# Transformer layers in one kernel: scores ahead of the last MLP unit, the MLP's second product in three f32r passes, key sums by a block of ones

## The chip, the cores and the metric

One core of one Trainium2 chip. The metric is the device time of one execution in microseconds, the median of three runs. PE is TensorE, PEld its weight loads, DVE VectorE, ACT ScalarE, POOL GpSimd, SP SyncE, whose queue issues the transfers.

## The reference

Two samples of 288 tokens of 192 channels pass a stack of blocks. 256 of the tokens come from a patch tokenizer with two layers of linear attention, 32 are text. Behind them stand an attention block without softmax, a mixture of 8 experts, 8 ordinary transformer layers and a second mixture of 8 experts. What the change touches is

```python
def _l1_normalize(t):                       # the attention block: q and k, over the tokens
    denom = jnp.maximum(jnp.sum(jnp.abs(t), axis=-2, keepdims=True), EPS)
    return t / denom
kv = jnp.einsum('bhnd,bhne->bhde', k, v)
out = jnp.einsum('bhnd,bhde->bhne', q, kv)

for l in range(8):                          # the transformer layers, 12 heads of 16, all float32
    out = out + _msa(_layernorm(out, ln1_g[l], ln1_b[l]), qw[l], qb[l], kw[l], kb[l], vw[l], vb[l])
    h = _layernorm(out, ln2_g[l], ln2_b[l])
    h = jax.nn.gelu(h @ w1[l].T + b1[l], approximate=False)     # 192 -> 768
    out = out + (h @ w2[l].T + b2[l])                           # 768 -> 192
```

## The kernel before

The five stages follow each other: tokenizer, attention, first mixture (`mix_*`), layers (`layers_*`), second mixture (`mix2_*`). Each engine has a function per stage, and the engines meet by semaphores, so the order of the calls in a function is the order on that engine.

**The layers.** A batch is one sample: 3 tiles of 96 tokens. The two batches are half a layer apart. `half(s, b, n, mlp_of, project_of)` is one step of the loop for every engine: batch b's attention in layer n, and beside it, for the other batch o, first the MLP of layer `mlp_of` and then the norm, queries and keys of layer `project_of`. `body(n)` is two halves, and the loop runs 7 times; `begin` and `end` hold the rest: 16 halves, 15 of them with an MLP beside them, and one MLP alone (`mlp`). Each engine's class overrides the calls that concern it; the rest are empty. In `half`:

- 18 row steps u (`row`, L1689): two score products each, of which VectorE takes the row maxima (L1962). Beside them for o: u=0 the last weighting of v (`weigh`, L1730), `collect` (the copy of PSUM to `oT`, L1967, on VectorE), `turn_back` (L1737), `merge` (L1972 to L1976: reciprocal, product, addition to the residual R), `norm` (VectorE's statistics, GpSimd's power at L1880 and L1882), `apply`, `turn` (L1653 on TensorE, L1800 on ScalarE, which writes `xT`; GpSimd adds the bias row to R, L1889). u=6 to 11: `up`, one product of 192 by 128 columns per step (L714), then ScalarE's gelu (L1840) into `hidT`. u=13 to 17 and one step behind: `down` (L1773), half of a token tile's second product in each of six units; VectorE adds a finished tile to R (L1987).
- `shift` (L1700, L1820, and the transfer at L1595) turns the row maxima of six heads into a row of `qk_stack`.
- 9 score steps k: `scores` (L1716) for step k+1, `exps` (two exponentials, L1833), `weigh` of step k. Beside them for o: `apply`, the turn at k = QUERY_AT - 2 = 1, `input_parts`, `query` (L1666) and `split` at k = 3 to 5, and `stack`: SyncE's three transfers of `qk_parts` to `qk_stack` for six heads (L1590). The next half's first row product waits for the first three.

A float32 product is two records on TensorE in the profile, an f32r product one. `hidT` and `w2` are float32. The first mixture's products are f32r already: each operand is split into a high part (rounded to f32r by ScalarE) and a low part (the rest, by VectorE), and three products are added; its down product (L1035) takes 128x96 weights and 192 columns.

SyncE loads `w2` for the next layer at the end of `body`, once the second batch has finished its down products.

**The attention block.** `attn_tensor` writes out TensorE's order: keys and values of five tiles (L714), `context(0)` (k by v, L772), `sums(0)` (L782: the sums of |k| over the tokens, three products of one column per 128 and per 64 channels), the sixth tile, `fold(0)` (L790), `context(1)`, `sums(1)`, outputs 0 and 1, `fold(1)`, outputs 2 to 5. VectorE masks the context to its heads (`mask`), and turns the sums into a scale per channel (`scales`, reciprocal, product with q's scale); ScalarE applies it when it copies the folded weights (`a_fold`, L832).

## Time and profile before

| what | us |
|---|---|
| median of 3 runs | 1092.85 (1086.31, 1092.85, 1099.14) |
| the profiled execution itself | 1074.25 |
| its span | 1072.3 |
| TensorE busy | 1016.4 |
| VectorE busy | 699.5 |
| ScalarE busy | 557.8 |
| GpSimd busy | 81.2 |
| mean granted clock | 0.985 |

The span is from the first to the last instruction of the profiled execution. A busy time is the union of an engine's instructions; overlapping weight loads are counted apart. The layers fill the stretch from about 275 to 921 us.

### The profile page before, as it was taken

The numbers are of one execution on the slowest core, as the hardware profiler recorded it, in microseconds if no ns is written. First come the engines' busy times: TensorE is split into PE (matmuls) and PEld (weight loads), VectorE is DVE, ScalarE is ACT, GpSimd is POOL, SyncE is SP. The second block draws the span as 40 slices with busy tenths as digits, with TensorE's granted clock in tenths as the row PEclk, the third lists the DMA queues.
The fourth block names the chain that finished last, engine by engine and source line by source line (L and its number), as shares of the span: only waits on it lengthen the run. The fifth ranks groups of instructions, "written<-read, shape, count | busy, mean of one in ns | idle before, by whom it ended". The sixth has DMA issues, their size and how long they took to land.

```text
span 1072.3 us, 19736 instructions
## 1 busy us (share of the span) xinstructions
PE 1016.4 (95%) x7123; PEld 794.0 (74%) x7123; DVE 699.5 (65%) x1688; ACT 557.8 (52%) x1016; POOL 81.2 (8%) x144
## 2 busy tenths in 40 slices
PE   6999999999899999999999999999999998999998
PEld 3778679999757756766766766766775775899997
DVE  0866647766866666666666666666676665586874
ACT  0543425663266466456455555556546555766562
POOL 1011010000010010100100100001001001000000
PEclk9999958999999999999999999999999999999999
DMA  9300012221221041032032041031031020432200
GB/s 353 104 2 1 1 30 82 88 87 43 62 59 34 19 106 50 1 105 50 1 105 50 1 105 50 1 105 50 7 99 50 26 71 2 136 100 69 75 1 17
DMA packets 36079, 64.19 MB, mean 60 GB/s; under 512 B 7128, under 2 KB 22016, under 8 KB 35264
## 3 DMA queue, kind: packets, MB, share of 16 engines
q1 hardware_dynamic: 36032, 63.55, 20.7%
q8 instruction: 31, 0.51, 0.2%
q14 instruction: 16, 0.13, 0.0%
HBM read 41.19 MB, written 0.44 MB: 39 GB/s over the span
## 4 chain that ended last, share of the span: by engine, by line
PE 81%; DVE 10%; ACT 5%; issue 2%; DMA 1%; POOL 0%; SPq 0%; ACTq 0%; DVEq 0%
PE bank L714 12%; PE bank L968 11%; PE bank L1716 10%; PE bank L1773 9%; PE bank L1730 8%; PE bank L1689 5%; PE bank L1035 4%; PE bank L2300 3%; DVE minus_max L1962 3%; PE bank L1666 3%; PE bank L1653 2%; PE bank L328 2%; PE bank L2301 1%; PE bank L1737 1%; ACT xT L1800 1%
## 5 line engine op out<-in xcount | busy, mean ns | idle before, releaser
L1962 DVE TENSOR_REDUCE minus_max<-bank 96x2 fp32r<-96x576 f32 x288 | 211.1, 749 | 89.2 <-PE bank L1689 88.0
L1833 ACT ACTIVATE probs<-bank 96x576 f32<-96x576 f32 x288 | 170.4, 643 | 54.8 <-PE bank L1716 51.6
L1689 PE MATMUL bank<-qk_stack 127*96 127x288 f32 x576 | 158.5, 360 | 3.8 <-DMA qk_stack<-qk_parts 1.5
L1716 PE MATMUL bank<-qk_stack 128*96 128x288 f32 x576 | 123.4, 322 | 9.5 <-ACT probs L1833 7.9
L1716 PEld LDWEIGHTS bank<-qk_stack 128*96 128x96 f32 x576 | 73.4, 161 | 72.1 <-ACT probs L1833 64.5
L714 PE MATMUL bank<-xT,w 128*128 128x288 f32 x384 | 109.5, 409 | 5.9 <-ACT xT L1800 5.9
L1689 PEld LDWEIGHTS bank<-qk_stack 127*96 127x96 f32 x576 | 83.5, 163 | 41.4 <-issue 14.8
L1773 PE MATMUL bank<-w,hidT 128*96 128x192 f32 x576 | 110.1, 328 | 0.2 <-ACT hidT L1840 0.2
L1730 PE MATMUL bank<-probs,v_ext 128*32 128x288 f32 x1152 | 99.7, 418 | 0.4 <-ACT probs L1833 0.4
L1773 PEld LDWEIGHTS bank<-w,hidT 128*96 128x96 f32 x576 | 89.2, 163 | 3.2 <-issue 2.1
L1840 ACT ACTIVATE hidT<-bank,m_cols 128x288 f32<-128x288 f32 x96 | 48.0, 500 | 79.6 <-PE bank L714 79.6
L714 PEld LDWEIGHTS bank<-xT,w 128*128 128x128 f32 x384 | 67.1, 189 | 20.6 <-issue 5.8
L968 PE MATMUL bank<-xA_parts,gate_up_parts 128*128 128x288 f32 x288 | 55.9, 303 | 0.8 <-ACT mid L2401 0.8
L1820 ACT ACTIVATE shift_rows<-bank 6x288 fp32r<-6x288 f32 x32 | 12.5, 391 | 77.5 <-PE bank L1700 77.5
L2415 ACT ACTIVATE mid<-bank,b_cols 128x576 f32<-128x576 f32 (+1 forms) x49 | 31.9, 665 | 40.2 <-PE bank L968 40.0
L2477 DVE TENSOR_TENSOR hid_low<-mid,hid_high 128x576 fp32r<-128x576 f32 (+1 forms) x61 | 37.0, 628 | 21.6 <-ACT hid_high L2395 21.2
L1824 ACT ACTIVATE v_ext<-bank 96x192 f32<-96x192 f32 x48 | 15.7, 326 | 67.3 <-PE bank L1677 67.1
L1955 DVE SCALAR_TENSOR_TENSOR qk_parts<-bank,p_cols,qk_parts 96x288 fp32r<-96x288 f32 x64 | 30.0, 509 | 26.0 <-ACT qk_parts L1815 25.3
L1880 POOL TENSOR_TENSOR veps<-mv,eps 128x3 f32<-128x3 f32 x31 | 6.0, 195 | 539.3 <-DVE mv L1923 539.3
L968 PEld LDWEIGHTS bank<-xA_parts,gate_up_parts 128*128 128x128 f32 x288 | 45.0, 195 | 1.0 <-ACT mid L2401 1.0
L1987 DVE TENSOR_TENSOR R<-R,bank 96x192 f32<-96x192 f32 x48 | 16.8, 351 | 41.2 <-PE bank L1773 41.2
L1730 PEld LDWEIGHTS bank<-probs,v_ext 128*32 128x32 f32 x1152 | 22.6, 108 | 28.1 <-issue 18.5
(345 smaller groups left out, 1919.0 us busy)
## 6 DMA issues: line engine op xcount, KB each, us to landing
qk_stack<-qk_parts SPq DMA_DIRECT2D x96, 216.0 KB, 3.6
w<-in_w SPq DMA_DIRECT2D x12, 576.0 KB, 5.0
w<-in_w_a SPq DMA_DIRECT2D x12, 384.0 KB, 4.5
patches<-in_patches SPq DMA_DIRECT2D x4, 1024.0 KB, 10.0
gate_up_w<-in_gate_up_a SPq DMA_DIRECT2D x8, 384.0 KB, 3.3
gate_up_w<-in_gate_up_b SPq DMA_DIRECT2D x16, 192.0 KB, 3.8
w<-in_w_b SPq DMA_DIRECT2D x16, 192.0 KB, 4.6
down_w<-in_down SPq DMA_DIRECT2D x8, 288.0 KB, 3.1
```

What stands on the lines that cost most here:

```text
L714: last = nc.tensor.matmul(out_ap, lhs(c), rhs(c), start=(c == 0), stop=(c == 1))
L968: last = nc.tensor.matmul(out_ap, w, x, start=(k == 0), stop=(k == len(passes) - 1))
L1035: last = nc.tensor.matmul(bank[0:TILE, 6 + i % 2, 0:D], hid_of(e)[:, x * F1C + c, b, tokens], down_of(e)[:, w, c, :], start=(c == 0 and x ...
L1666: last = nc.tensor.matmul(bank[0:HALF, SIDE + which, 0:TOK], qk_w_parts[:, w, c, which * HALF:(which + 1) * HALF], pT_parts[:, x, c, :], s ...
L1689: last = nc.tensor.matmul(bank[0:TILE, 2 * (u % 2) + r, 0:TOK], qk_stack[0:SHIFT_ROW, b, 2 * g + r, 0, j * TILE:(j + 1) * TILE], qk_stack[ ...
L1716: last = nc.tensor.matmul(bank[0:TILE, 2 * (u % 2) + r, 0:TOK], qk_stack[:, b, 2 * g + r, 1, t * TILE:(t + 1) * TILE], qk_stack[:, b, 2 * ...
L1730: last = nc.tensor.matmul(bank[32 * r:32 * r + 32, 4 + quad % 2, 0:TOK], v_ext[:, b * NT + t, 4 * quad + r, :], probs[:, (2 * k + r // 2) ...
L1773: last = nc.tensor.matmul(bank[0:TILE, SIDE + j % 2, 0:D], hidT[:, c, j * TILE:(j + 1) * TILE], w2[:, c, :], start=(c == 0), stop=(c == ML ...
L1833: nc.scalar.activation(probs[0:TILE, u % 4, :, :], bank[0:TILE, 2 * (u % 2):2 * (u % 2) + 2, 0:TOK], ACT.Exp, scale=float(DH) ** -0.5).the ...
L1840: nc.scalar.activation(hidT[:, m, :], bank[:, SIDE + m % 2, 0:TOK], ACT.Gelu, bias=m_cols[:, M_B1 + m:M_B1 + m + 1]).then_inc(gelu_ready[b ...
L1962: nc.vector.tensor_reduce(minus_max[:, j, 2 * g:2 * g + 2], bank[0:TILE, 2 * (u % 2):2 * (u % 2) + 2, 0:TOK], AX.X, ALU.max, negate=True). ...
L2477: nc.vector.tensor_tensor(hid2_low[:, m, b, :], mid2[:, m, b, :], hid2_high[:, m, b, :].bitcast(F32), ALU.subtract).then_inc(hid2_lo, 1)
```

## The change

Three sets of edits:

1. *Order.* In `half` the first `scores` stand ahead of the MLP's last down unit. QUERY_AT goes from 3 to 4: turn, queries, splits and stack of the other batch come one score step later, and the first `collect` ahead of the turn. The last quad's `collect` goes from VectorE to ScalarE. `up` waits for the two halves of `xT` one by one.
2. *Second product.* `w2` is split into `w2_high` (ScalarE, two copies, into the space of `down_parts`) and `w2_low` (GpSimd, two subtractions, into `hid_parts`), once per layer, in the half whose MLP is batch 0's. ScalarE does each gelu twice, into `hid_new` (float32) and `hid_high` (f32r); GpSimd subtracts the two into `hidT`. `down` runs three f32r passes: high by high, high by low, low by high. `w2` is loaded one half earlier.
3. *Attention.* `sums` multiplies a block of ones with |k|, so that the sums stand in every partition, 192 columns wide; `scales` makes `a_krec` of them (reciprocal and head mask) and `mask` multiplies the context with it. `a_fold` then needs q's scale alone. Sums come ahead of the context, scales ahead of the mask, and three outputs ahead of `fold(1)`.

```diff
             def sums(b):
                 pe.wait_ge(tv_copied, T_SUM + NT + 1)
                 pe.wait_ge(a_kabs_ready, (b + 1) * NT)
-                for m in range(2):
-                    n = CH[m]
-                    for j in range(NT):
-                        last = nc.tensor.matmul(bank[0:n, SUMS + b, m:m + 1], a_kabs[:, b * NT + j, m * 128:m * 128 + n],
-                                                ones[0:TILE, 0:1], start=(j == 0), stop=(j == NT - 1))
+                for j in range(NT):
+                    last = nc.tensor.matmul(bank[:, SUMS + b, 0:D], ones[0:TILE, 0:128], a_kabs[:, b * NT + j, :],
+                                            start=(j == 0), stop=(j == NT - 1))
...
             def scales(b):
+
                 dve.wait_ge(tk_turned, T_SUM + b + 1)
+                step(nc.vector.tensor_scalar(a_krec[:, b, :], bank[:, SUMS + b, 0:D], 1e-12, None, ALU.max))
+                step(nc.vector.reciprocal(a_krec[:, b, :], a_krec[:, b, :]))
                 for m in range(2):
                     n = CH[m]
...
+                    step(nc.vector.tensor_tensor(a_krec[0:n, b, m * 128:m * 128 + n], a_krec[0:n, b, m * 128:m * 128 + n],
+                                                 head16[0:n, 0:n], ALU.mult))
...
-        QUERY_AT = 3
+        QUERY_AT = 4
...
             s.shift(b, n, 1)
+            s.scores(b, n, 0)
             if mlp_of is not None:
                 for k in range(ROWS - DOWN_AT, DOWNS):
                     s.down(o, mlp_of, k)
             if project_of is not None:
                 s.norm(o, project_of, 0)
-            s.scores(b, n, 0)
...
+                def load_down(self, n):
+                    sp.wait_ge(mlp_low, PER_LOW * n + LOW + 2)
                     load_w2(sp, n + 1)
...
                 def up(self, b, n, m):
                     if m == 0:
                         pe.wait_ge(w1_in, n * 32 + 32)
-                        pe.wait_ge(xT_up[b], 2 * n + 2)
                     if m >= 2:
                         pe.wait_ge(gelu_ready[b], n * MLPC + m - 1)
...
+                    for c in range(2):
+                        if m == 0:
+                            pe.wait_ge(xT_up[b], 2 * n + c + 1)
...
+                    per = 3 * MLPC // 2
+                    for q in range(second * per, (second + 1) * per):
+                        p, c = divmod(q, MLPC)
+                        if j == 0 and p == 0 and c == MLPC - 1:
+                            pe.wait_ge(gelu_ready[b], n * MLPC + MLPC)
+                        if j == 0 and p == 1 and c == 0:
+                            pe.wait_ge(mlp_low, PER_LOW * n + LOW + 2)
+                        if j == 0 and p == 2:
+                            pe.wait_ge(mlp_low, low_by(b, n, c))
+                        x = hidT[:, c, tokens] if p == 2 else hid_high(c)[:, tokens]
+                        last = nc.tensor.matmul(bank[0:TILE, SIDE + j % 2, 0:D], x, (w2_low if p == 1 else w2_high)[:, c, :],
+                                                start=(q == 0), stop=(q == 2 * per - 1))
...
+                def collect(self, b, n, o):
+                    if o < QUADS - 1:
+                        return
+                    act.wait_ge(pv_done[b], n * STEPS + STEPS)
+                    nc.scalar.activation(oT[:, o % 2, :], bank[:, 4 + o % 2, 0:TOK], ACT.Copy).then_inc(o_copied[b], 1)
...
-                    nc.scalar.activation(hidT[:, m, :], bank[:, SIDE + m % 2, 0:TOK], ACT.Gelu,
-                                         bias=m_cols[:, M_B1 + m:M_B1 + m + 1]).then_inc(gelu_ready[b], 1)
+                    if m >= 2:
+                        act.wait_ge(mlp_low, low_by(b, n, m - 2))
+                    for to in (hid_new[:, m % 2, :], hid_high(m)):
+                        last = nc.scalar.activation(to, bank[:, SIDE + m % 2, 0:TOK], ACT.Gelu, bias=m_cols[:, M_B1 + m:M_B1 + m + 1])
+                    last.then_inc(gelu_ready[b], 1)
...
+                def down_weights(self, n, part):
+                    if part == 0:
+                        act.wait_ge(w2_in, n * 16 + 16)
+                        for c in (slice(0, MLPC // 2), slice(MLPC // 2, MLPC)):
+                            nc.scalar.activation(w2_high[:, c, :], w2[:, c, :], ACT.Copy).then_inc(w2_split, 1)
...
+                def down_weights(self, n, part):
+                    c = slice(part * MLPC // 2, (part + 1) * MLPC // 2)
+                    pool.wait_ge(w2_split, 2 * n + SPLIT + part + 1)
+                    nc.gpsimd.tensor_tensor(w2_low[:, c, :], w2[:, c, :], w2_high[:, c, :].bitcast(F32), ALU.subtract).then_inc(mlp_low, 1)
+
+                def up(self, b, n, m):
+                    pool.wait_ge(gelu_ready[b], n * MLPC + m + 1)
+                    nc.gpsimd.tensor_tensor(hidT[:, m, :], hid_new[:, m % 2, :], hid_high(m).bitcast(F32),
+                                            ALU.subtract).then_inc(mlp_low, 1)
```

The order on TensorE at the end of a half's row steps, in the loop: the last row product, two down units (in f32 three products each), the turn of the maxima (L1700, L1726), the first scores (L1716, L1742). Before:

```order
L1689 MATMUL bank<-qk_stack 96x288 x2
L1773 MATMUL bank<-w,hidT 96x192 x3
L1700 MATMUL bank<-ident_r,minus_max 6x96 x3
L1773 MATMUL bank<-w,hidT 96x192 x3
L1716 MATMUL bank<-qk_stack 96x288 x8
L1730 MATMUL bank<-probs,v_ext 32x288 x4
```

And now, where `down_parts` is `w2_high`, `hid_parts` `w2_low`, and `hid_top`, `xA_parts` and `xB_parts` hold the high parts of the gelu:

```order
L1715 MATMUL bank<-qk_stack 96x288 x2
L1812 MATMUL bank<-down_parts,hid_top 96x192 x3
L1812 MATMUL bank<-down_parts,xA_parts 96x192 x2
L1812 MATMUL bank<-down_parts,xB_parts 96x192
L1812 MATMUL bank<-hid_parts,hid_top 96x192 x3
L1726 MATMUL bank<-ident_r,minus_max 6x96 x3
L1735 ISA
L1742 MATMUL bank<-qk_stack 96x288 x4
L1812 MATMUL bank<-hid_parts,xA_parts 96x192 x2
L1812 MATMUL bank<-hid_parts,xB_parts 96x192
L1812 MATMUL bank<-down_parts,hidT 96x192 x6
L1742 MATMUL bank<-qk_stack 96x288 x4
```

The last unit has moved behind the first four score products, and a unit is nine products.

The order on GpSimd in the first half of `body`, from the power for the MLP's norm on. Before:

```order
L1880 TENSOR_TENSOR veps<-mv,eps 128x3
L1882 TENSOR_TENSOR rstd<-veps,minus_half 128x3
L1886 ISA
L1887 ISA
L1889 TENSOR_TENSOR R<-R,m_row 96x576
```

Now, with the two parts of `w2_low` (L1949) around it:

```order
L1949 TENSOR_TENSOR hid_parts<-w,down_parts 128x576
L1934 TENSOR_TENSOR veps<-mv,eps 128x3
L1936 TENSOR_TENSOR rstd<-veps,minus_half 128x3
L1940 ISA
L1941 ISA
L1943 TENSOR_TENSOR R<-R,m_row 96x576
L1948 REGISTER_ALU
L1949 TENSOR_TENSOR hid_parts<-w,down_parts 128x576
L1952 REGISTER_ALU
L1953 TENSOR_TENSOR hidT<-hid_new,hid_top 128x288
```

The first part stands ahead of the norm's power, the second behind the bias row, and then the six subtractions of the up steps.

The order on TensorE in the attention block, before and after in one piece: the key sums (L782, now L781) and the context of batch 0 (L772, now L773):

```order
-L714 MATMUL bank<-a_w,xT 96x384 x10
-L772 MATMUL bank<-a_kv 128x128 x3
-L772 MATMUL bank<-a_kv 64x64 x3
-L782 MATMUL bank<-ones,a_kabs 128x1 x3
-L782 MATMUL bank<-ones,a_kabs 64x1 x3
...
+L715 MATMUL bank<-a_w,xT 96x384 x10
+L781 MATMUL bank<-a_kabs,ones 128x192 x3
+L773 MATMUL bank<-a_kv 128x128 x3
+L773 MATMUL bank<-a_kv 64x64 x3
```

Six products of one column are three of 192 and stand ahead of the context.

## Rows read from the trace of the kernel before

**Rows 1.** Page, its head: busy time of each engine; granted clock in 40 slices.

```profile
PE 1016.4 (95%) x7123; PEld 794.0 (74%) x7123; DVE 699.5 (65%) x1688; ACT 557.8 (52%) x1016; POOL 81.2 (8%) x144
...
PEclk9999958999999999999999999999999999999999
```

**Rows 2.** Page: the chain that ended last, by engine.

```profile
PE 81%; DVE 10%; ACT 5%; issue 2%; DMA 1%; POOL 0%; SPq 0%; ACTq 0%; DVEq 0%
```

**Rows 3.** Chain that ended last, in order of time: start us, us, what.

```profile
531.41 0.66 ACT probs L1833
...
546.51 0.49 PE bank L1689 x2
...
600.57 0.97 PE bank L714 x4
...
607.41 0.98 PE bank L1773 x6
608.62 1.01 PE bank L1773 x6
609.64 0.28 PE bank L1716 x2
609.94 0.66 ACT probs L1833
...
611.68 0.62 PE bank L1730 x8
...
613.00 0.62 PE bank L1730 x8
```

**Rows 4.** Groups by line and shape: busy us, mean ns, idle before us and its releaser.

```profile
L1716 PE MATMUL bank<-qk_stack 128*96 128x288 f32 x576 | 123.4, 322 | 9.5 <-ACT probs L1833 7.9
L714 PE MATMUL bank<-xT,w 128*128 128x288 f32 x384 | 109.5, 409 | 5.9 <-ACT xT L1800 5.9
...
L1840 ACT ACTIVATE hidT<-bank,m_cols 128x288 f32<-128x288 f32 x96 | 48.0, 500 | 79.6 <-PE bank L714 79.6
...
L1889 POOL TENSOR_TENSOR R<-R,m_row 96x576 f32<-96x576 f32 x16 | 22.6, 1410 | 17.7 <-DVE xn L1929 17.7
```

**Rows 5.** Stretches: us, busy of PE, PEld, DVE, ACT, POOL, clock, DMA share, GB/s.

```profile
136.00:138.00 2.00, 2.00 (x12) 1.30 (x11) 0.85 (x6) 0.00 (x0) 0.00 (x0) 0.63 0.93 283
...
166.00:168.00 2.00, 2.00 (x13) 2.00 (x12) 0.45 (x1) 0.65 (x1) 0.00 (x0) 0.69 0.02 6
```

**Rows 6.** Timeline of TensorE, one down product of the mixture: start us, us, operation.

```profile
253.55 5.12 PE L1035 MATMUL bank<-down_parts,hid_parts 128*96 128x192 f32 x54
...
258.50 0.59 PE L968 MATMUL bank<-xA_parts,gate_up_parts_b 128*128 128x288 f32 x3
```

**Rows 7.** Timeline of VectorE and GpSimd at the start of a half.

```profile
627.97 0.35 DVE L1976 TENSOR_TENSOR R<-R,o_tmp 96x192 f32<-96x192 f32 x1
...
629.65 0.19 POOL L1880 TENSOR_TENSOR veps<-mv,eps 128x3 f32<-128x3 f32 x1 [17.16 <-DVE mv L1923]
```

**Rows 8.** Timeline: GpSimd's 128x3 addition, first alone, then beside VectorE subtractions.

```profile
886.92 0.19 POOL L2176 TENSOR_TENSOR veps<-mv,eps 128x3 f32<-128x3 f32 x1 [18.05 <-DVE mv L2004]
...
922.84 0.42 POOL L2176 TENSOR_TENSOR veps<-mv,eps 128x3 f32<-128x3 f32 x1 [14.52 <-DVE mv L2004]
```

**Rows 9.** Timeline and source line: loads of qk_stack.

```profile
539.83 4.39 SPq L1590 DMA_DIRECT2D qk_stack<-qk_parts  x6
...
DMA to landing us min/median/max: 2.9/3.6/4.9
```

**Rows 10.** Timeline of TensorE in attention; groups: VectorE's reciprocals.

```profile
135.35 1.27 PE L782 MATMUL bank<-ones,a_kabs 96*128 96x1 f32 x12
...
136.55 3.60 PE L714 MATMUL bank<-a_fold,a_qT 128*96 128x192 f32 x8
...
L1972 DVE RECIPROCAL o_rec<-bank 96x12 f32<-96x12 f32 x48 | 10.9, 226 | 13.4 <-PE bank L1737 13.4
...
L568 DVE RECIPROCAL tq_sum<-tq_max 128x8 f32<-128x8 f32 x8 | 1.6, 203 | 0.3
```

72 lines of the change are left out of this document (44 added, 28 removed).

## Prediction

> **What bounds the kernel now.** I read the page first. Its first part gives TensorE 1016.4 us of the 1072.3 us span; its clock row is full except for two slices in the attention block [rows 1]. The chain that ended last is 81% TensorE and 10% VectorE [rows 2]. So a change pays where TensorE has less to do, where it waits, or where its clock falls.
>
> Next I read the chain in order of time over two halves of the layer loop. The same step, the first exponential of a half, stands at 531.41 and, two halves on, at 609.94 us [rows 3], so a half lasts 39.27 us. There are 16 halves, and 15 carry another batch's MLP; one MLP stands alone at the end. At a half's end the chain reads: last piece of the second product (608.62, 1.01 us), first scores (609.64, a pair of them 0.28 us), 0.66 us on an exponential, and only at 611.68 the first weighting by v; the next weighting comes 1.32 us later, which is a step of this stage [rows 3]. TensorE is idle there: the group of score products has 9.5 us of idle time before it, 7.9 of them for the exponentials [rows 4].
>
> Last I read stretches. From 136.5 us to about 167 us the granted clock is 0.50, the 1.2 GHz level, though TensorE is busy 2.00 of every 2.00 us before and after it falls [rows 5].
>
> **The change part by part.**
>
> *Second product in three f32r passes (T1).* Now six records of the f32 product take 0.98 us on the chain (607.41) [rows 3], 0.163 each. The mixture's down product has the new form exactly, f32r, 128x96 weights, 192 columns: 54 of them start at 253.55 and the next product at 258.50 [rows 6], 0.092 us each. A unit of three f32 products becomes nine f32r ones: 0.83 us for 0.98, gain 0.15. Five of six units in a half stand between row products on the chain: 0.75. Against it: the turn of the row maxima waits for the last reduction, and now hangs some 0.13 us on it, because the unit that hid it is shorter. Gain 0.6 per half.
>
> *Scores ahead of the last unit (T2).* The first scores now stand before the sixth unit. From the first scores to the first weighting is 609.64 to 611.68, 2.04 us [rows 3], set by exponentials of 0.66 us and not by TensorE. The unit of 0.83 us fits into its gaps, so the whole unit leaves the chain: 0.98. The row norm of the other batch starts some 0.35 us later, but its turn moves from step 1 to step 2 (one step is 1.32 us), so it stays hidden.
>
> *First chunk of the up product as soon as its half of xT is there (T3).* TensorE's idle time before the up products is 5.9 us in 16 places [rows 4], 0.37 each, and that is all that can come back, since a row product fills the rest. I take 0.30.
>
> *What is added beside the chain.* ScalarE does every gelu twice, 0.50 us each [rows 4]: up to 1.0 us per up unit, where an up unit and the row product beside it take 0.97 + 0.28 = 1.25 us [rows 3]. GpSimd's subtraction of 128x288: no such row; its addition of 96x576 takes 1.41 us [rows 4]. Half the columns should be half of that, 0.7; at worst the full 1.41. The ring gelu, subtraction, next gelu but one has two units, 2.5 us, for 1.0 + 1.41 + some 0.2 of signals = 2.6, so even the worst costs 0.1 us a pair. I take 0.7 and no cost. The last quad's copy goes from VectorE to ScalarE, which has just ended its exponentials; the chain has a copy of the same 288 columns before and after: nothing, or some 0.1 either way.
>
> *Split of w2, once per layer.* ScalarE copies 576 columns twice (as long as an exponential of 576, 0.66 each, in its idle time), GpSimd subtracts 576 columns twice, about 1.4 us each as the addition in [rows 4]. The first would run from about 627.4 to 628.9. VectorE's addition of R and o_tmp, both in SBUF, stands at 627.97, and GpSimd's own norm work at 629.65 [rows 7]. So GpSimd is free in time by 0.7 us, but the two engines meet. Ends: nothing, or VectorE waits to 628.9, 0.9 us, in 8 halves: 0 to 7.2 us. The nearest rows: GpSimd's 128x3 addition took 0.19 us alone and 0.42 us beside VectorE subtractions with two SBUF operands [rows 8]. It more than doubled, so there is a price; I take 3 us in all. By the Trainium skill ("SBUF — State Buffer", section "Who interferes with whom") a VectorE instruction with two SBUF inputs and a GpSimd one that reads SBUF exclude each other for a whole instruction: it would be the 7.2 us. The row is of tiny instructions and decides neither.
>
> *Queries one step later (T4).* Of the six loads issued from 539.83 to 544.22 the third completes the first six heads; it starts about 1.4 us in and lands 3.6 us later (at most 4.9): 544.8. The next half's first row product stands at 546.51 [rows 9], 1.7 us of cover. With the queries one step (1.32 us) later the cover falls to about 0.4; against the slowest landing it is minus 0.9. Ends: 0 and 15 x 0.9 = 13.5 us; most landings lie at the median, so 0.1 each, 1.5 us.
>
> Layers: 15 x (0.6 + 0.98 + 0.3) = 28.2. The lone MLP: 6 units of 0.15 and 0.3 give 1.2. Minus 3, minus 1.5: 24.9, say **25 us**.
>
> *Attention's key sums (T5).* Now 12 records with one column, in 1.27 us, twice [rows 10]; new, 3 f32 products of 192 columns, 6 x 0.163 = 0.98. VectorE's scales grow from 128x1 to 128x192. Its reciprocal takes 203 ns for 8 elements and 226 for 12 [rows 10]: some 5.7 ns an element, or 1.25 us for 192; if that slope is an accident of PSUM and SBUF operands it is 0.35, as the addition of 192 columns in [rows 7]. With the clamp and two masks that is 1.2 to 2.2 us per batch, and now mask, fold and output wait for it. For batch 0 the last value product (about 1.3 us) and the context products cover it; for batch 1 three outputs do. The new order exposes about 0.6 us before output 3. Net of the work alone: between -1 and +2 us, I take 0.
>
> *The clock.* It fell at 136.5 us, right behind the second group of one-column products (135.35, 1.27 us) [rows 5, 10], with no idle time. Ahead stood products of 96 rows and then those with hardly a column. After it eight output records of 192 columns took 3.60 us, 0.45 each, against 0.163 at the full clock. At full speed 24 records would take 3.9 us for some 10.8. Three things can happen. It falls as before: 0. It holds past the outputs and falls in the turns and router products that follow, again products with few columns: 7 us. It holds throughout: 7, and half of the 5 us of mixture work before 167, and part of the turns: 13. The new sums fill the array, so I take the middle, **7 us**. By the Trainium skill ("TensorE: Matmul & The Clock Gate", section "HAM oscillation") what lowers the clock is an idle gap of TensorE; by that the sums cannot matter and this term is 0. The stretch does not agree [rows 5]: it fell at 2.00 us busy of 2.00.
>
> The sum is made against the profiled execution, 1074.25 us (span 1072.3 and 2 around it); the median of the runs is 1092.85, 18.6 higher, and none of the three is below 1086. I carry the gain over as it is: 1092.85 - 25 - 7 = 1060.9, **1061**.
>
> **The rivals.**
> 1. *The clock falls as before.* For: the products of 96 rows and the transposes stay. 1092.85 - 25 = 1068. Against: the rows just before the fall.
> 2. *The clock holds throughout.* 1092.85 - 25 - 13 = 1055. Against: router products of 8 columns and turns of 96 come next.
> 3. *GpSimd holds VectorE in the w2 split.* The full 7.2 us in place of 3: 1065. This is also what the skill's rule gives.
> 4. *The half is not TensorE's after the change.* The first row product waits 0.9 us for the stack, and in the exponential stage ScalarE's two exponentials a step are the bound, so T2 gives only TensorE's idle time, 7.9 / 16 = 0.49. Then a half gains 0.6 + 0.49 + 0.3 - 0.9 = 0.49: 15 x 0.49 + 1.2 - 3 = 5.6, with half of the clock's 7 about 9: 1084. For: two exponentials of up to 0.66 against a step of 1.32.
> 5. *Slower: GpSimd's subtraction sets the up stage.* The ring allows 2.5 - 1.0 - 0.2 = 1.3 us for it. Each further microsecond costs 3 us a half (three pairs), 45 us over 15 halves. From 2.01 us (0.71 over, 32 us) the change loses. At 2.2 us (0.9 over, 41 us) it is 1102. Against: 1.41 us is the measured time of twice the columns, though of 96 rows and with one operand repeated.
>
> **How the numbers follow.** Forecast 0.27; rival 1 0.24, rival 2 0.16, rival 3 0.12, rival 4 0.14, rival 5 0.07. The likeliest is the forecast, 1061. The range must hold eight tenths: from 1047 (clock holds, split and stack cost nothing: 1092.85 - 29.4 - 13 is 1050, less 3 for the runs' spread) to 1085 (just beyond rival 4); rival 5 and some of the ends lie outside. A measurement of this kernel can tell about 1% (10.9 us), bounds 1082 and 1104. Faster: the first four, 0.79, and a little of rival 4, 0.80. Same: most of rival 4 and some of 5, 0.14. Slower 0.06.
>
> **What would show it.** In the profile after: the down unit at 0.83 us on the chain and nine f32r records for six; between first scores and first weighting no idle time of TensorE, with the unit in it; a half of 37.4 to 37.8 us where it was 39.3; gelu groups of 192 records; GpSimd's 128x288 near 0.7 us; VectorE's 96x192 addition still 0.35 us beside the split; a granted clock of 1.00 at 137 to 145 us. Wrong would be: a half above 38.5, with TensorE idle before the first row product (rival 4) or before up products behind gelu (rival 5); a clock of 0.50 from 137 on takes out the 7 us.

## The result and the profile after

| | before | after |
|---|---|---|
| median (4 executions each) | 1089.58 us | 1036.55 us |
| all | 1081.86, 1086.31, 1092.85, 1099.14 | 1035.80, 1036.48, 1036.62, 1036.96 |
| profiled execution, its span, mean clock | 1074.25, 1072.3, 0.985 | 1036.48, 1034.7, 0.997 |

Ratio 0.9535, 95% interval 0.9474 to 0.9596: faster by 53 us. I had predicted 1061 and a range from 1047 to 1085; the measured time lies 24 us under the forecast and 10 us under the range. On the profiled executions the gain is 37.8 us, where I had forecast 31.9; the other 15 us are on the medians alone. Executions of the kernel before differ by the clock that TensorE is granted, by up to 40 us in time, so below I list them one by one where a ratio hides it.

The head of the page after, and its clock row:

```profile
PE 982.7 (95%) x7399; PEld 771.5 (75%) x7399; DVE 697.4 (67%) x1668; ACT 611.4 (59%) x1144; POOL 180.7 (17%) x256
...
PEclk9999999999999999999999999999999999999999
...
PE 76%; DVE 15%; issue 3%; ACT 3%; DMA 2%; POOL 0%; SPq 0%; ACTq 0%; DVEq 0%
```

TensorE is busy 33.7 us less; the notch in the clock row of [rows 1] is gone, GpSimd has more than twice its work, and VectorE's share of the chain rose from 10% [rows 2] to 15%. Groups by shape (busy us, mean ns, idle before and its releaser):

```profile
L1715 PE MATMUL bank<-qk_stack 127*96 127x288 f32 x576 | 151.9, 347 | 8.8 <-DVE minus_max L2026 6.0 <-DMA qk_stack<-qk_parts 1.5
L1790 PE MATMUL bank<-xT,w 128*128 128x288 f32 x384 | 111.0, 413 | 0.1
L1742 PE MATMUL bank<-qk_stack 128*96 128x288 f32 x576 | 115.5, 315 | 1.0 <-ACT probs L1872 0.8
L1888 ACT ACTIVATE hid_new<-bank,m_cols 128x288 f32<-128x288 f32 x96 | 48.1, 502 | 44.2 <-PE bank L1790 44.0
L1953 POOL TENSOR_TENSOR hidT<-hid_new,hid_top 128x288 fp32r<-128x288 f32 x48 | 38.3, 799 | 35.1 <-ACT hid_top L1888 35.0
L1692 PE MATMUL bank<-pT_parts,qk_w_parts 128*96 128x288 f32 x192 | 31.7, 300 | 4.9 <-DVE pT_parts L2012 4.1 <-DVE qk_parts L2019 0.8
L2042 DVE TENSOR_TENSOR R<-R,o_tmp 96x192 f32<-96x192 f32 x48 | 22.1, 460 | 1.7
```

Against [rows 4]: TensorE's idle time before scores fell from 9.5 to 1.0 us, before up products from 5.9 to 0.1. Two waits are new: 6.0 us of row products for the row maxima, 4.1 us of queries for `pT_parts`. The end of a half in the chain that ended last (start us, us, what), beside [rows 3]:

```profile
505.51 0.81 PE bank L1812 x9
506.32 0.27 PE bank L1715 x2
506.58 0.81 PE bank L1812 x9
507.39 0.28 PE bank L1715 x2
...
508.58 0.30 PE bank L1726 x3
508.88 0.67 PE bank L1742 x4
509.55 0.80 PE bank L1812 x9
510.35 0.71 PE bank L1742 x4
511.06 0.62 PE bank L1756 x8
```

A down unit is nine records and 0.81 us. The sixth now lies between scores: from the first scores to the first weighting it is 2.18 us with the unit in it and no wait, where it was 2.04 us without the unit. Stretches (us, busy of PE, PEld, DVE, ACT, POOL, clock, DMA share, GB/s), beside [rows 5], and the one short fall that this execution has:

```profile
136.00:138.00 2.00, 2.00 (x9) 0.99 (x9) 1.79 (x7) 0.00 (x0) 0.00 (x0) 1.00 0.77 244
166.00:168.00 2.00, 1.98 (x19) 1.80 (x18) 2.00 (x7) 2.00 (x1) 0.00 (x0) 1.00 0.00 0
305.80:309.20 3.40, 3.40 (x10) 2.58 (x11) 1.74 (x3) 1.44 (x4) 1.99 (x2) 0.50 0.01 3
```

Where the 37.6 us of span went, by two marks: the first exponential of the layers starts at 282.6 us (296.1 before, 13.5 less), from it to the last one it is 580.4 us (603.7 before, 23.3 less), and from there to the end 171.7 (172.5 before, 0.8 less).

### The profile page after: what moved, and what is told of

Read it like the earlier page. It is cut to its first block, busy times and chain, and to the rows that moved or that the text cites. A ratio compares the mean times of both kernels' runs of the same rounds, so it can differ in the third digit from the quotient of the medians.

```text
span 1034.7 us, 20740 instructions
## 1 busy us (share of the span) xinstructions
PE 982.7 (95%) x7399; PEld 771.5 (75%) x7399; DVE 697.4 (67%) x1668; ACT 611.4 (59%) x1144; POOL 180.7 (17%) x256
## 4 chain that ended last, share of the span: by engine, by line
PE 76%; DVE 15%; issue 3%; ACT 3%; DMA 2%; POOL 0%; SPq 0%; ACTq 0%; DVEq 0%
PE bank L968 10%; PE bank L1790 9%; PE bank L1742 8%; PE bank L1756 8%; PE bank L1715 7%; PE bank L1812 6%; DVE minus_max L2026 4%; PE bank L1035 4%; PE bank L2366 3%; PE bank L1692 3%; PE bank L1679 2%; PE bank L715 2%; PE bank L328 2%; PE bank L2367 1%; DVE R L2042 1%
## 5 line engine op out<-in xcount | busy, mean ns | idle before, releaser
L1715 PE MATMUL bank<-qk_stack 127*96 127x288 f32 x576 | 151.9, 347 | 8.8 <-DVE minus_max L2026 6.0
L1742 PE MATMUL bank<-qk_stack 128*96 128x288 f32 x576 | 115.5, 315 | 1.0 <-ACT probs L1872 0.8
L1715 PEld LDWEIGHTS bank<-qk_stack 127*96 127x96 f32 x576 | 79.4, 163 | 47.3 <-DVE minus_max L2026 17.3
L1742 PEld LDWEIGHTS bank<-qk_stack 128*96 128x96 f32 x576 | 72.4, 161 | 55.1 <-ACT probs L1872 38.4
L1888 ACT ACTIVATE hid_new<-bank,m_cols 128x288 f32<-128x288 f32 x96 | 48.1, 502 | 44.2 <-PE bank L1790 44.0
L2481 ACT ACTIVATE mid<-bank,b_cols 128x576 f32<-128x576 f32 (+1 forms) x49 | 31.9, 667 | 40.2 <-PE bank L968 40.0
L1953 POOL TENSOR_TENSOR hidT<-hid_new,hid_top 128x288 fp32r<-128x288 f32 x48 | 38.3, 799 | 35.1 <-ACT hid_top L1888 35.0
L1993 DVE TENSOR_SCALAR xn<-R,mv,rstd 96x192 f32<-96x192 f32 x93 | 29.6, 372 | 20.0 <-POOL rstd L1936 20.0
L1949 POOL TENSOR_TENSOR hid_parts<-w,down_parts 128x576 fp32r<-128x576 f32 x16 | 22.9, 1431 | 110.6 <-ACT down_parts L1897 110.6
L968 PE MATMUL bank<-xB_parts,gate_up_parts 128*128 128x288 f32 x192 | 41.0, 295 | 0.0
```

The costliest lines, as they stand in the source:

```text
L968: last = nc.tensor.matmul(out_ap, w, x, start=(k == 0), stop=(k == len(passes) - 1))
L1715: last = nc.tensor.matmul(bank[0:TILE, 2 * (u % 2) + r, 0:TOK], qk_stack[0:SHIFT_ROW, b, 2 * g + r, 0, j * TILE:(j + 1) * TILE], qk_stack[ ...
L1742: last = nc.tensor.matmul(bank[0:TILE, 2 * (u % 2) + r, 0:TOK], qk_stack[:, b, 2 * g + r, 1, t * TILE:(t + 1) * TILE], qk_stack[:, b, 2 * ...
L1888: last = nc.scalar.activation(to, bank[:, SIDE + m % 2, 0:TOK], ACT.Gelu, bias=m_cols[:, M_B1 + m:M_B1 + m + 1])
L1953: nc.gpsimd.tensor_tensor(hidT[:, m, :], hid_new[:, m % 2, :], hid_high(m).bitcast(F32), ALU.subtract).then_inc(mlp_low, 1)
```

## The experiments

Each ran beside the kernel before. For the layer loop I use the lengths of the halves, from the first exponential of one to that of the next: they agree within 0.1 us from one half to the next but one, and a fall of the clock sticks out of them. Halves alternate between two lengths; the split of w2 stands in those of the first column. The table has the lengths of halves without a fall, in us, and TensorE's waits (total between 300 and 870 us of the span, named by what is waited for). An indented kernel is named by what it adds to the one above without indent; "back" means that this wait of the kernel before is there again:

```
kernel                                      halves        mean   waits of TensorE in the loop
before                                      39.0  39.5    39.25  probs 6.6, xT 5.6, xn 7.8
 attention + scores first                   39.2  39.6    39.4   xT 5.6, xn 16.9
 attention + scores first + turn later      39.2  39.5    39.35  xT 5.6, xn 7.8, oT 13.8
 attention + the three moves                38.2  38.5    38.35  xT 5.6, xn 7.8, pT_parts 3.6
 attention + whole order set (f32 product)  37.7  38.0    37.85  xn 7.8, pT_parts 3.6
after                                       37.8  37.3    37.55  minus_max 5.8, xn 9.2, pT_parts 3.6
 after, split of w2 spread                  37.4  37.3    37.35  xn 9.1, pT_parts 3.6
 after, xT as a whole again                 38.2  37.8    38.0   xT back, 5.6
 after, scores back                         38.5  38.0    38.25  probs back, 7.1
 after, turn and queries back               (40.2) 38.2          xn 16.0
```

In brackets stands a length that has a fall in it.

### TensorE's clock

**The kernel before, unchanged (before_again, before_look).** No edit.

> The kernel before, unchanged. The gain in the profiled executions is 37.8 us (1074.25 to 1036.48), on the medians 53. Theory A: the missing 15 us are TensorE's clock too: executions of this kernel differ in how long the clock stays low, and its profiled one was a lucky one. Then time and granted clock go together over its executions: 1074 at 0.985, some 1090 at 0.965 to 0.975, 1099 at 0.96 or less, with most of the loss behind the profiled 31 us at half speed. Theory B: the spread of 17 us has another source (transfers, the start of the program): then all executions list 0.983 to 0.987, whatever their time.

Measured: 12 executions from 1060.35 (clock 0.999) to 1096.13 (0.965). With those that ran beside the other experiments and the first four there are 84 executions of this kernel, from 1060.35 to 1099.95; 35 lie under 1065 and 47 above 1070. Time goes with the clock: 0.999 is 1060.4 to 1061.3 (24 executions), 0.996 is 1063.7 to 1064.5, 0.976 is 1083.6 to 1085.5, 0.965 is 1096.1 to 1097.1. Theory A holds and B falls. Also new: the execution that was profiled here (1063.94 us, clock 0.996) has no fall in the attention block; its granted clock is 1.00 from 136 to 138 and from 166 to 168 us. So the long fall of [rows 5] isn't there each time.

> The kernel before, one more look, for the place of its low executions (22 of 35 so far above 1070, 1085 the commonest; a fall in the attention block explains 13.5 of the 25 us above its lowest). If it falls in such an execution: theory E has, beside or in place of the long fall at 136, short falls of 3.4 us in the layer loop, whole numbers of halves apart, each some 1.6 us; the rival has one longer fall at another place, as in the mixture's end.

Measured: 1093.15 us at a mean clock of 0.968, so the profile fell in an execution with a low clock. Stretches of it:

```profile
137.20:167.90 30.70, 30.70 (x129) 23.13 (x129) 14.77 (x56) 10.30 (x19) 4.80 (x12) 0.50 0.10 31
...
437.00:441.00 4.00, 2.88 (x17) 1.82 (x18) 3.93 (x8) 3.13 (x6) 2.46 (x3) 1.00 0.00 0
441.00:444.40 3.40, 3.40 (x9) 2.50 (x9) 1.05 (x2) 0.50 (x1) 0.00 (x0) 0.50 0.00 0
444.40:448.00 3.60, 3.60 (x19) 2.86 (x19) 1.81 (x3) 1.51 (x3) 0.00 (x0) 1.00 0.00 0
478.00:482.00 4.00, 3.12 (x18) 1.90 (x19) 3.92 (x8) 3.12 (x6) 2.45 (x3) 1.00 0.25 61
482.00:485.40 3.40, 3.40 (x10) 2.49 (x9) 1.04 (x2) 0.50 (x1) 0.00 (x0) 0.50 0.00 0
```

The long fall is there, and 11 short ones (mostly one per half, 41.0 us apart), all at one place: 1.2 to 1.5 us behind the end of the last transpose of the second norm's turn, for ten of them as the first up products begin. TensorE was busy 2.9 to 3.1 of the 4.0 us ahead of those ten, and no single idle stretch in there is longer than 0.6 us. A half with one is 41.2 for 39.5, or 40.7 for 39.0: 1.7 us each. 11 x 1.7 and the 13.5 of the long one are 32.2; 1093.15 - 1060.4 is 32.8, so these falls account for this execution. A short one in each of 15 halves and the long one would be 39.0 us by the same prices, an estimate; the highest execution of this kernel lies 39.6 above the lowest.

**Attention edit alone (att_alone, att_alone_look), and the changed kernel without it (no_att).** The third set of the diff, alone or undone.

> Before with the attention edit alone. Theory A: this edit takes the whole of the clock's loss away, also in the executions that are slower than the profiled one: profiled execution 1061 (1074.25 - 13.5), all timed ones within 3 us of it, a clock of 0.995 or more, so 0.974 of the median of before. Theory B: the edit is worth its 13.5 us and the spread stays: a median of 1076 (0.988) and executions 10 to 20 us apart. Third: it needs the order set as well, then the clock falls again elsewhere and the profiled execution stays at 1074.

> The changed kernel with the attention block of before: order set and second product in three passes alone. Theory A: profiled execution about 1050 (1036.5 + 13.5), and the timed ones above it and spread over 15 us as those of before, median about 1065 (0.978 of before), clocks 0.965 to 0.985. Theory B: about 1050 in all executions. In both the layer loop is 24 us shorter than before, from the first exponential to the end.

Measured: att_alone 1061.39 to 1083.36 (12 executions, median 1074.94, ratio 1.0022, interval 0.9974 to 1.0071): both theories wrong. Lowest against lowest, the edit costs 1.0 us (1061.4 against 1060.4). It doesn't end the spread, which is 22 us where the 35 executions of before on that chip have 37. That fits a long fall that is gone and short ones that stay (22 us would be 13 of them), but it is not shown, since neither profile of this kernel fell in such an execution. no_att: 1036.74, 1037.00, 1037.06, 1038.80, 1046.86, 1052.18. Again neither: its lowest executions are within 1 us of those of the whole change, and what is left of the spread is up to 15 us, about the size of the long fall.

> Before with the attention edit alone, one more look, for the place of its low executions (7 of 12 were at 1073 to 1083, 12 to 22 us above the lowest, with the sums of 192 columns in place). If the profile falls in such an execution: either the granted clock is 0.50 in the attention block again (130 to 170 us), then the sums' columns do not hold it, or it is low elsewhere, in the layer loop, behind stretches with gaps (scores and exponentials), and the attention edit does hold its own place.

Measured: 1061.82 at 0.999, the granted clock 1.00 at 136 to 138 and 166 to 168 us. This execution has no fall, so it couldn't decide.

**One-column sums at the new places (sums_narrow).**

```diff
-                    last = nc.tensor.matmul(bank[:, SUMS + b, 0:D], ones[0:TILE, 0:128], a_kabs[:, b * NT + j, :],
-                                            start=(j == 0), stop=(j == NT - 1))
+                    for c in (0, 64):
+                        last = nc.tensor.matmul(bank[:, SUMS + b, 0:1], a_kabs[:, b * NT + j, c:c + 128], ones[0:TILE, 0:1],
+                                                start=(j == 0 and c == 0), stop=(j == NT - 1 and c == 64))
```

> The changed kernel, with each key-sum product of 192 columns replaced by two products of one column (128 rows of keys as weights), at the same places; the sums of the other 191 columns are left out. Columns theory: products of hardly a column are what lowered the clock at 136.5 us in the kernel before, so the granted clock falls to 0.50 right behind the second group again, at about 135 to 138 us, and stays there some 30 us: profiled execution 1048 to 1051. Order theory: the sums' place ahead of the context products, or the other order of the outputs, is what counts: the clock stays full, 1036 to 1037.

Measured: 1050.42, 1050.43, 1052.48 and one 1036.87. Its profile:

```profile
133.00:135.00 2.00, 2.00 (x14) 1.47 (x15) 1.22 (x3) 1.21 (x3) 0.00 (x0) 1.00 0.00 0
136.00:138.00 2.00, 2.00 (x12) 1.55 (x11) 1.90 (x5) 0.00 (x0) 0.00 (x0) 0.50 0.92 288
...
166.00:168.00 2.00, 2.00 (x10) 2.00 (x10) 1.84 (x6) 0.04 (x1) 0.00 (x0) 0.50 0.56 145
```

The long fall is back: in the profile at its old place, and by the times in three of four executions, at its old price (1050.43 - 1036.87 = 13.6 us). With 192 columns at the same places the changed kernel had none in ten. So it is the form of these products and not their place. The form changed in two ways that no run separates: one moving column for 192, and |k| as the weights where the ones had been. This kernel also works on with wrong sums, but the kernel before falls there with the right ones. Over all profiles: with one-column sums three of five have the long fall; with wide sums none of fourteen, and one of these (the kernel with its scores back) has a shorter one, 6.8 us from 151.4 on. TensorE was busy 4.00 of the 4.00 us ahead of it, with turns of 96 columns, filling products of 128 and router products of 8.

**The changed kernel again (after_again).** No edit.

> The changed kernel, unchanged, in more executions. Theory C (new, behind the first four runs): whether the clock falls is drawn anew in each execution, and the change makes the draw better but not certain: of 12 executions some 1 to 4 are at 1047 to 1052, with clocks of 0.981 to 0.986, as those of the kernel with the old attention block were. Theory D: the change as a whole ends the falls: all within 1.5 us of 1036.5, clock 0.997 or more.

Measured: 1036.01 to 1038.25 in six executions, clocks 0.996 to 0.998. None is at 1047 or above, so theory C falls; theory D holds but for its narrow bound, since 1038.25 is 1.75 us above 1036.5 and not 1.5. The twelve executions of before on that chip ran from 1060.54 to 1099.57. Its profile, of the execution at 1038.25, has two short falls in the loop, so they have become rare, not impossible.

### What the order set earns

**Order and attention alone (order_att).** The second set of the diff undone.

> The changed kernel with the second product of the MLP as before (f32, gelu once, no split of w2): order and attention edits alone. By the steps of the prediction at full clock: before 1060.4, attention edit +1.0 (lowest of its 12 executions), order -15 x 1.28 - 0.3 + 1.5 = -18: 1043.4; so the three passes are worth 7 net of the split. Rival 4 (the exponentials set the score stage): order -8, 1053. On the clock: if the order edits (fewer idle gaps between scores) ended the second kind of fall, executions are at 1043 or at most 1057; if the three passes did, as with the attention edit alone, up to 1065, more than half of them 10 us or more above the lowest.

Measured: 1040.56, 1041.22, 1041.41, 1044.63, clocks 0.997 to 0.999; halves 37.7 and 38.0. The order set gives 1.4 us a half (39.25 to 37.85; T2 and T3 had 1.28), and its profile has no short fall. The execution at 1044.63 has a clock of 0.998, so its 3.4 us more have another source, which no run shows. The three passes are worth 4 to 5 us with the split as it stands, not 7.

**Scores alone (att_scores), with the turn (att_scores_turn), with the first copy too (att_order3).** All on before with the attention edit; the third is:

```diff
-        QUERY_AT = 3
+        QUERY_AT = 4
...
             s.shift(b, n, 1)
+            s.scores(b, n, 0)
             if mlp_of is not None:
                 for k in range(ROWS - DOWN_AT, DOWNS):
                     s.down(o, mlp_of, k)
             if project_of is not None:
                 s.norm(o, project_of, 0)
-            s.scores(b, n, 0)
...
                 if k < STEPS - 1:
                     s.weigh(b, n, k)
+                if k == NT - 1:
+                    s.collect(b, n, 0)
```

> Before with the attention edit and the first scores ahead of the last unit of the second product, nothing else (f32 product, queries at step 3). Theory E (formed on the short falls of the clock that the kernel with its scores back showed in the layer loop, two or four halves apart, each costing 1.6 us): this one move both takes the unit out of the chain and fills the gaps behind which the clock falls. Then halves of 38.0 to 38.4 us (39.25 before), lowest execution 1046 to 1048 (1061.4 - 15 x 0.98), and all 12 within 4 us of it, clock 0.995 or more. Rival: the move gives its microsecond, but the falls stay as with the attention edit alone: half of the executions 10 to 20 us above the lowest.

> Before with attention edit, first scores ahead of the last unit, and the turn and queries of the next layer one step later. With the scores alone a half was 39.2 and 39.6 us, no shorter than before (39.0, 39.5), and TensorE waited 0.6 us for xn in every half instead of for the exponentials. Theory F: the two moves only pay together, since the norm chain behind the last unit (3.3 us from its end to the turn) is what the turn waits for: halves 38.0 to 38.3 here. Rival: the gain of the order set sits in the first chunk of the up product and in ScalarE's copy of the last quad: still 39.0 to 39.5.

> The kernel with attention edit, scores ahead of the last unit and turn one step later, and now the copy of the first quad (oT) ahead of VectorE's step for the turn. Scores and turn together had earned nothing either (39.2 and 39.5 us), with 0.9 us a half of TensorE waiting for oT. Theory G: three moves are one edit: the wait for oT goes and halves are 38.2 to 38.6 (order_att's 37.7 and 38.0, and 0.45 a half for the first chunk of the up product, which is not in here). Rival: the next wait takes its place, ScalarE's copy of the last quad being the fourth move that is needed: 38.9 or more. On the clock: with the wait for both halves of xT still there, short falls remain possible, executions up to 10 us above the lowest.

Measured: 1066.29 to 1075.07 (six), 1070.96, and 1054.00 to 1056.16 (five). The first earned nothing: its halves are 39.2 and 39.6, so theory E had its first half wrong. The second earned nothing either, so F fell too. Only with the third did a half become 1.0 us shorter, and G held. The waits of TensorE (line, releaser, us, times, longest) tell how each wait took the place of the last, in the order of the three kernels:

```profile
PE bank L1650 <- DVE xn L1926: 16.9, 29, 0.7
PE bank L713 <- ACT xT L1797: 5.6, 15, 0.4
PE bank L1734 <- DVE oT L1964: 0.5, 3, 0.2
```

```profile
PE bank L1734 <- DVE oT L1964: 13.8, 18, 1.0
PE bank L1650 <- DVE xn L1926: 7.8, 15, 0.6
```

```profile
PE bank L1652 <- DVE xn L1928: 7.8, 15, 0.6
...
PE bank L1665 <- DVE pT_parts L1947: 3.6, 14, 0.3
PE bank L1736 <- DVE oT L1966: 1.4, 9, 0.2
```

In before it had been 6.6 us for the exponentials. With the scores first, the norm chain behind the last unit is what the turn at step 1 waits for (xn, 9 us more); with the turn at step 2 its VectorE work stands ahead of the copy of the first quad (oT, 13 us more); with that copy ahead of the turn, 3.6 us for `pT_parts` are the only new wait above 1.4. All three still have short falls (three, four and four in their profiles), so these moves without the rest of the order set don't hold the clock.

**The same from the other side (scores_back, query3, up_back).** The changed kernel with the scores behind the last unit, with QUERY_AT 3, and with

```diff
-                            pe.wait_ge(xT_up[b], 2 * n + c + 1)
+                            pe.wait_ge(xT_up[b], 2 * n + 2)
```

> The changed kernel with the first scores again behind the last unit of the second product. Read from the first exponentials to the last and thence to the end, which the clock hardly touches. Step T2: a half is 0.98 us longer less what the unit shrank by (0.81 for 0.98), so 0.81: 15 halves, 12 us: the layers 592.5 us from first to last exponentials (580.4 now), an execution at full clock 1048 to 1049. Rival 4: only TensorE's idle time comes back, 0.49 a half: 7 us, 1044.

> The changed kernel with the turn and the queries one step earlier again (as before the change). Theory F: TensorE waits for xn 0.6 us or more in each half, and the half is 0.6 to 1.2 us longer: 37.9 to 38.5 without a split, 38.4 to 39.0 with one; an execution at full clock 1045 to 1054. Rival: 37.3 and 37.8 as now.

> The changed kernel with the first up product waiting for both halves of xT again. Step T3: 0.30 us a half, 4.5 us, the group of up products with 5 us of idle time before it, halves of 37.6 and 38.1, 1041. On the clock: all the short falls of the kernel before stood right behind the turn of the second norm, ahead of the first up products; if it was this wait that made that place weak, they come back here: executions of 1045 to 1060 and clocks under 0.99; if not, all are within 3 us of the lowest.

Measured: 1056.30 (one execution), 1058.15 (one execution), and 1049.10 to 1050.53 (four executions, all at 0.991 or 0.992). Halves without a fall are 38.0 and 38.5 in the first (0.7 more than after, between T2's 0.81 and rival 4's 0.49); 38.2 in the second (0.9 more), whose other halves nearly all have a fall and are 40.2; 37.8 and 38.2 in the third (0.45 more, T3 had 0.30). In all three the short falls are back: five, seven and four in the profiles. They stand at the place of before, around the second norm's turn; here is up_back's second:

```profile
457.00:460.50 3.50, 2.23 (x12) 1.22 (x12) 3.42 (x8) 2.71 (x5) 2.25 (x3) 1.00 0.27 65
460.50:463.90 3.40, 3.17 (x8) 2.41 (x9) 1.24 (x3) 1.02 (x3) 1.59 (x2) 0.51 0.00 0
```

The edit costs 13 us against the changed kernel (1049.6 against 1036.6): 6.7 for the wait itself (15 x 0.45), and most of the rest for falls in every fourth half, 1.6 us each.

The profiles show what the falls go with. All 33 short falls in the loops of the changed kernel and its variants (after, after_again, no_att, scores_back, query3, up_back, split_mid, both_moved) stand in halves with a split of w2. At the second norm's turn TensorE has more idle time in those. Stretches of 4.0 us that end 1.4 to 1.5 us behind the last transpose of that turn, in order: before; after with and without a split; split_spread, of which more below, with and without:

```profile
511.80:515.80 4.00, 2.88 (x17) 1.82 (x18) 3.92 (x8) 3.15 (x6) 2.46 (x3) 1.00 0.00 0
```

```profile
529.80:533.80 4.00, 2.92 (x15) 1.89 (x16) 3.93 (x8) 2.78 (x5) 2.85 (x4) 1.00 0.21 57
567.00:571.00 4.00, 3.33 (x19) 2.19 (x20) 3.92 (x8) 3.07 (x6) 2.41 (x3) 1.00 0.00 0
```

```profile
527.50:531.50 4.00, 3.43 (x19) 2.26 (x20) 3.92 (x8) 3.17 (x6) 2.81 (x4) 1.00 0.21 58
564.90:568.90 4.00, 3.33 (x19) 2.19 (x20) 3.92 (x8) 3.15 (x6) 2.46 (x3) 1.00 0.00 0
```

In order_att the same stretches have 3.44 and 3.33 us busy, and its profile has no fall either. Yet such a stretch does not always bring a fall: the first line stands in the profile of before, which has no short fall, and is as busy as the one of before_look that fell at 441.0 (2.88 too). What decides between two executions stays open. Shown is that up_back, in all four executions, has the lower clock and the longer time, and that the single executions of scores_back and query3 have falls where ten executions of the changed kernel have clocks of 0.996 or more.

### The split of w2

**One step later (split_mid), and with the merge one step later too (both_moved).** `down_weights(mlp_of, 0)` behind the second norm; `merge` at k = 4 and 7 for 3 and 6.

> The changed kernel with the first part of w2's split moved one step later, behind the second norm's two small operations on GpSimd, so that it no longer stands beside VectorE's addition of R and o_tmp. If GpSimd's subtraction is what stretches that addition from 0.35 to 1.0 us (theory: the two engines exclude each other, rival 3 of the prediction), the addition is 0.35 us again in all halves and the eight halves with a split fall from 37.8 to 37.1 - 37.3: 4 to 6 us in all, 1031 to 1032.5. If those halves are longer for ScalarE's two copies or for the product itself: no change, 1036.5. If the subtraction now meets another VectorE operation with two operands in SBUF, that one is stretched: no gain or a loss of up to 3 us.

> The same, and each quad's merge one step later, so that VectorE makes the inputs of the queries (pT_parts) before it merges. In the changed kernel TensorE waits 3.6 us in 14 places for pT_parts (0.26 each), behind reciprocal, product and addition of the merge. Theory: that wait goes, 3.6 us less than with the split alone: 1027.5 to 1029. Rival: the merge now stands before the splits of the queries, and TensorE waits there instead or the next stack comes later: the same as with the split alone, or up to 4 us more.

Measured: 1043.31 to 1049.48 (four) and 1047.43 to 1053.42 (six), clocks 0.983 to 0.994: both slower than the changed kernel. The halves with a split and without a fall became 38.2, short falls are back (seven and nine in the profiles, most of them in halves with a split), and the timeline (start us, us, operation) shows what the subtraction meets now:

```profile
530.92 0.85 POOL L1936 TENSOR_TENSOR rstd<-veps,minus_half 128x3 f32<-128x3 f32 x1
531.74 1.40 POOL L1949 TENSOR_TENSOR hid_parts<-w,down_parts 128x576 fp32r<-128x576 f32 x1
531.81 2.02 DVE L1993 TENSOR_SCALAR xn<-R,mv,rstd 96x192 f32<-96x192 f32 x3
```

The first of three `xn` takes 1.44 us where it took 0.37, and TensorE's turn waits 1.54 us for it. TensorE's wait for `pT_parts` stayed at 3.1 us between 400 and 860 us with and without the later merge. So the theory of both_moved is wrong too: the wait isn't behind the merge. In both_moved VectorE is idle 13.1 us in all before it makes `pT_parts`, until ScalarE's high parts are there.

**Spread (split_spread).** GpSimd's first part stands behind the bias row, the second between the third and fourth hidden chunk. The counts that the waits for them name move along and are left out here:

```diff
                     if UP_AT <= u < UP_AT + MLPC:
                         s.up(o, mlp_of, u - UP_AT)
+                        if o == 0 and u - UP_AT == 2:
+                            s.down_weights(mlp_of, 2)
```

> The changed kernel with GpSimd's two parts of w2's split moved: the first to where the second stood (behind the bias row), the second between the third and fourth hidden chunk; no VectorE operation with all its tensors in SBUF stands there. Theory: the split costs the eight halves in which it stands only by the engines excluding each other (37.8 us against 37.3 where there is none, while with the f32 product the same halves were 37.7 and 38.0, so 0.8 each): then those halves fall to 37.0 - 37.1, 6 us in all, 1030 to 1031 in all executions. Rival: GpSimd's 0.80 us a chunk and 1.4 us more in the middle hold the gelus back (a ring of two): TensorE waits up to 1 us before the later up products and little or nothing is gained: 1035 to 1038.

Measured: 1031.32, 1031.92, 1032.42, 1033.12, 1033.23, 1033.58, clocks 0.998 to 1.000, no fall in the loop of its profile: by the medians 3.8 us below the changed kernel, all six executions under all ten of that one, and the fastest version here (0.9684 of before on that chip, interval 0.9613 to 0.9755). It ran on another chip than after_again; the lowest execution of before was the same on both (1060.52 and 1060.54 us). Halves with a split are 37.4, not 37.0. From the first exponential to the last it is 575.7 us for 580.4: 8 x 0.4 = 3.2 us by the halves with a split, and 1.7 for the one short fall that the other profile has. VectorE's addition of R and o_tmp, first in the changed kernel, then here (x48: min/median/max ns):

```profile
L2042 DVE TENSOR_TENSOR R<-R,o_tmp x48: 353/354/998, 290.1 to 866.2; 96x192 f32<-96x192 f32 x48
```

```profile
L2049 DVE TENSOR_TENSOR R<-R,o_tmp x48: 353/354/357, 291.2 to 862.5; 96x192 f32<-96x192 f32 x48
```

## Why the prediction was right and wrong

**The step that failed is the last one**, "I carry the gain over as it is", from the profiled execution to the median. The median that I started from held 32 us of a low clock (1092.85 against 1060.4 at full clock), and my sum took 7 us of clock off it, having looked only at the one fall of the profiled execution. I had written down that no execution was below 1086 while the profiled one took 1074.25, and drew nothing from it. By the runs: 24 us of the gain is work (1060.4 to 1036.5), 29 are clock (1089.6 - 1060.4). A long fall of 13.5 us and short ones of 1.7 us (eleven in one profile) come and go from one execution to the next.

**The clock term (T5's other half).** That the form of the sums brings the long fall was right (sums_narrow), though not in each execution; 7 us was too little even for the profiled execution, where it was 13.5, about rival 2's 13. And the order set needed a clock term of its own, which I did not give it: the short falls in the loop all stand at the second norm's turn, with TensorE idle for part of the time before them. The rule of the Trainium skill ("TensorE: Matmul & The Clock Gate", section "HAM oscillation"), that idle time lowers the clock, I had set aside for a fall at 2.00 us busy of 2.00. It fits the short falls, though in the loop of before_look that idle time comes in pieces of 0.6 us and less (0.57 and 0.44 ahead of the one at 441.0), and not the long one.

**T1.** The unit took 0.81 us (0.83 forecast). From order_att to after, the halves without a split went from 38.0 to 37.3, a gain of 0.7 (0.6 forecast), those with one from 37.7 to 37.8. With the split spread the mean is 37.35 for 37.85, so three passes and split together give 0.5 a half.

**The split, 3 us (ends 0 to 7.2).** VectorE's addition was stretched from 0.35 to 0.99 us in eight halves:

```profile
526.79 1.43 POOL L1949 TENSOR_TENSOR hid_parts<-w,down_parts 128x576 fp32r<-128x576 f32 x1 [13.58 <-ACT down_parts L1897]
...
527.45 0.99 DVE L2042 TENSOR_TENSOR R<-R,o_tmp 96x192 f32<-96x192 f32 x1
528.17 1.49 PE L1703 MATMUL bank<-l_qkv_w,pT 128*96 128x96 f32 x12
```

It began 0.66 us into the subtraction and ended 0.22 us after it. The cost is 48 x (460 - 354 ns) = 5.1 us of VectorE, and TensorE waits 5.8 us in 8 places for the row maxima behind it; taking it away gave 3.2 us of work and, with the fall, 3.8 of time. So rival 3's mechanism is the right one. Its price of 7.2 was too high for what the move gave back, and my 3, which I had hung on an instruction of three columns, came near it by luck. If the halves with a split would else have gained the 0.7 of the others, the split costs 8 x 0.8 = 6.4 us in all, an estimate, and half of that is still in split_spread; no run shows where. By the Trainium skill ("SBUF — State Buffer", section "Who interferes with whom") a VectorE operation with two tensors from SBUF and a GpSimd one that reads SBUF exclude each other for a whole instruction; this row agrees, since the addition ended only behind the subtraction. `xn` in split_mid shows the same for an operation with one tensor from SBUF and two scalars a partition: it too ended only behind the subtraction.

**T2 and T4.** The size was near (0.98 forecast; 0.7 measured in scores_back, 0.9 for the three moves together), the reason half right. I had priced T2 by itself and entered T4 as a cost of 1.5 us. The stack's cover held: the transfers kept TensorE waiting 1.5 us in both kernels, landing in 3.5 us, so T4 costs nothing there. But T2 has no value without T4, nor both without the copy of the first quad, which my sum did not price. Rival 4 did not come: only 1.0 us of TensorE's idle time is left before scores.

**T3** gave 0.45 a half for the 0.30 forecast. It also helps to hold the clock: without it (up_back) TensorE is busy 2.63 us in the stretch at the turn where it is 2.92 with it, in halves with a split. It doesn't do so alone, since scores_back and query3 have it and have falls.

**Not forecast**: 3.8 us more of waiting for `pT_parts` (4.1 for 0.3), already inside the 1.4 a half of the order set. **GpSimd's 128x288** took 0.80 us (0.7 forecast), and the up products have 0.1 us of idle time before them, so rival 5's mechanism never began. **T5's work** is +1.0 us by the lowest executions of att_alone (0 forecast, the ends -1 to 2); in the changed kernel and no_att the first exponential starts at 282.6 and 282.1 us, 0.5 apart. Its reciprocal:

```profile
130.18 1.35 DVE L867 RECIPROCAL a_krec<-a_krec 128x192 f32<-128x192 f32 x1
```

It takes 1.35 us for 192 elements; by the slope of 5.7 ns an element I had estimated 1.25.

**The layers** together: 25 forecast. Measured 23.3 + 0.8, and 1.7 more for the one short fall in the profile after: 25.8. A half of 37.55 stands in the forecast 37.4 to 37.8. So the account of the layers was good to 1 us in its total, in part because errors in its terms went against each other, and the time was 24 us off by the clock.

## What to carry to other kernels

When the timed executions of a kernel lie far from the profiled one, or from each other, compare their clocks first, and make the sum from the full-clock time plus a clock term of its own; a profile is one draw. Closing a small wait can be worth more than its length if the clock falls behind it: opening one of 0.45 us a half, 6.7 us in all, cost 13 us here.

Before moving one step of an interleaved order, follow the chain to the next wait and the one after: here three moves made one gain, and one or two of them alone made none. A helper engine's long SBUF operation is to be placed by what the other engine does in those microseconds, not by whether the helper is free.

## What the runs showed of the hardware

- The same program on the same chip is granted different clocks: 1060.52 us at 0.999 and 1099.95 at 0.962 in one series of eleven. Each short fall lasts 3.4 us at 1.2 GHz and costs 1.6 to 1.7 us.
- There are two kinds of stretch ahead of a fall. In one TensorE is idle in pieces: busy 2.9 to 3.1 of 4.0 us in before_look, with no idle piece longer than 0.6 us ahead of the falls in the loop. In the other it is busy throughout: on products of one column ahead of the fall at 136.5 us in before; on turns, filling products and router products of 8 columns ahead of those at 151.4 us in scores_back and 905.4 us in both_moved. Whether they share a cause is open.
- GpSimd held VectorE up to its own end when both worked from SBUF and GpSimd had begun first: 0.35 us became 0.99 and 0.37 became 1.44 beside a subtraction of 1.4 us, which was not longer for it (1.43 us in after, 1.43 in split_spread, where no VectorE operation was stretched). Row maxima, read from PSUM, kept their mean of 749 ns (748 in att_scores) with and without the split.
